# Whole-row first loads, a later projection and a longer warm-up in a four-layer adapted MLP kernel

## What was changed

x is loaded by one transfer that is issued first, and all weights by transfers of two units in whole rows (8 KB a partition), also the first ones. x is split ahead of the weights, in other parts. The projection and the first adds move from behind rows 1 and 2 to behind rows 2 and 3 (counted from 0). 44 warming matmuls instead of 18 run ahead of the first row. The gather of `agu` waits for unit 2.

```diff
-X_PARTS = [(0, 1), (1, 3), (3, 5), (5, 8)]
-W_PARTS = [(0, 0, 2), (0, 2, 4), (0, 4, 6), (0, 6, 8), (1, 0, 4), (1, 4, 8), (2, 0, 8), (3, 0, 8)]
+X_PARTS = [(0, 1), (1, 2), (2, 4), (4, 6), (6, 8)]
+W_PARTS = [(0, 0, 1), (0, 1, 2), (0, 2, 4), (0, 4, 8), (1, 0, 4), (1, 4, 8), (2, 0, 8), (3, 0, 8)]
...
-FIRST_ADD = 2
-WARM_UP = 18
+FIRST_ADD = 3
+WARM_UP = 44
...
         def _(sp):
-            def load_x(n):
-                k = slice(*X_PARTS[n])
-                sp.dma_start(res[:, k, :], x[:, k, :]).then_inc(x_in[n], 16)
-
-            for n, (u, a, b) in enumerate(W_PARTS):
-                c = slice(a * P, b * P)
-                sp.dma_start(raw_unit(u)[:, c], weights[u // 2][:, u % 2 * UNIT + a * P:u % 2 * UNIT + b * P]
-                             ).then_inc(first_in[n], 16)
-                if n == 0:
-                    load_x(0)
-                if n + 1 < len(X_PARTS):
-                    load_x(n + 1)
-            sp.wait_ge(x_split, len(X_PARTS))
-            for u in range(2 * EARLY - 2, 2 * EARLY):
-                sp.dma_start(raw_unit(u), weights[u // 2][:, u % 2 * UNIT:(u % 2 + 1) * UNIT]
-                             ).then_inc(first_in[len(W_PARTS) + u % 2], 16)
-            for q in range(EARLY, N_LOADS):
+            sp.dma_start(res[:], x).then_inc(x_in, 16)
+            for q in range(N_LOADS):
...
             gather(G_B0, b_raw[0:GRP], b0)
+            pool.wait_ge(split_done, split_count(2))
             gather(G_AGU, agu_raw[:], agu)
...
+            for n in range(len(X_PARTS)):
+                first_x_hi(n)
             for n in range(len(W_PARTS)):
                 first_hi(n)
-                if n == 0:
-                    first_x_hi(0)
-                if n + 1 < len(X_PARTS):
-                    first_x_hi(n + 1)
                 if W_PARTS[n][0] == 2:
                     a0_hi()
...
+            for n in range(len(X_PARTS)):
+                first_x_lo(n)
+                if n == 2:
+                    find_rows()
             for n in range(len(W_PARTS)):
                 first_lo(n)
-                if n == 0:
-                    first_x_lo(0)
-                    find_rows()
-                if n + 1 < len(X_PARTS):
-                    first_x_lo(n + 1)
...
-                if m == 1:
+                if m == FIRST_ADD - 1:
                     pe.wait_ge(factor_done, F_A0)
```

More of the change, by code:

```diff
@@ L36 @@
 N_LOADS = (N_UNITS + 1) // 2
-EARLY = 3
 RAWS = 3
@@ L178, in adapted_layers @@
         bias_mask_in = sem("bias_mask_in")
-        x_in = [sem(f"x_in{k}") for k in range(len(X_PARTS))]
-        first_in = [sem(f"first_in{n}") for n in range(len(W_PARTS) + 2)]
+        x_in = sem("x_in")
         raw_in = [sem(f"raw_in{s}") for s in range(RAWS)]
@@ L410, in unit_hi @@
                 s, q = (u // 2) % RAWS, u // 2
[L411 to L414, removed]
+                act.wait_ge(raw_in[s], 16 * (q // RAWS + 1))
                 if u == U_DT:
@@ L426, in first_hi @@
                 c = slice(a * P, b * P)
-                act.wait_ge(first_in[n], 16)
+                act.wait_ge(raw_in[u // 2], 16)
                 rounded(whi[:, u, c], raw_unit(u)[:, c]).then_inc(hi_done, 1)
@@ L485, in first_x_hi @@
                 k = slice(*X_PARTS[n])
-                act.wait_ge(x_in[n], 16)
+                act.wait_ge(x_in, 16)
                 rounded(xhi[:, k, :], res[:, k, :]).then_inc(x_hi, 1)
+            for n in range(len(X_PARTS)):
+                first_x_hi(n)
             for n in range(len(W_PARTS)):
                 first_hi(n)
-                if n == 0:
-                    first_x_hi(0)
-                if n + 1 < len(X_PARTS):
-                    first_x_hi(n + 1)
                 if W_PARTS[n][0] == 2:
```

## The program it belongs to

```python
x = x + x @ W.T + b + (x @ A0[i0]) @ B0[i0] * 2
gate = x @ Wg.T + 0.5 * (x @ Ag[i1].T) @ Bg[i1].T       # 2752 wide
up   = x @ Wu.T + 0.5 * (x @ Au[i1].T) @ Bu[i1].T
h    = silu(gate) * up
x = x + h @ Wd.T + 0.5 * (h @ Ad[i1].T) @ Bd[i1].T
x = x + (x @ B2[i2].T) @ A2[i2].T
x = x + (x @ B3[i3].T) @ A3[i3].T
```

## Where the time went without the edit

| | us |
|---|---|
| median of 3 runs (all: 245.81, 248.24, 274.82) | 248.24 |
| time of the profiled execution | 246.98 |
| span of its slowest core | 245.2 |
| spans of its 8 cores | 240.2 to 245.2 |
| TensorE matmuls busy | 229.9 (94%) |
| TensorE weight loads busy (beside the matmuls) | 203.4 (83%) |
| VectorE busy | 161.4 (66%) |
| ScalarE busy | 128.9 (53%) |
| share of TensorE in the chain that ended last | 86% |

### One profiled run, no edit

How to read it: one execution, slowest core, us unless ns; L and a number is a source line. 1 busy time by engine, 2 the same in 40 slices (tenths; PEclk the granted TensorE clock), 3 DMA queues, 4 the chain that set the end, 5 groups by cost and what they waited for, 6 DMA issues and landing times.

```text
span 245.2 us, 3483 instructions; the slowest of 8 cores (240.2 to 245.2 us)
## 1 busy us (share of the span) xinstructions
PE 229.9 (94%) x1352; PEld 203.4 (83%) x1352; DVE 161.4 (66%) x253; ACT 128.9 (53%) x213; POOL 19.8 (8%) x34
## 2 busy tenths in 40 slices
PE   7179999999999999999999999999999999999980
PEld 6168889888888888988888988888988888888970
DVE  1346899579866677657888657866856565565223
ACT  3345665468755567545777547755744433333010
POOL 8220110004410100000200000000000000000000
PEclk9659999999999999999999999999999999999996
DMA  5999665535995565453596544544574445600005
GB/s 79 203 297 333 204 228 193 195 151 193 289 314 215 174 234 184 183 180 108 190 291 229 182 168 138 179 174 170 187 262 171 174 171 179 242 11 0 0 0 174
DMA packets 8768, 44.43 MB, mean 181 GB/s; under 512 B 1104, under 2 KB 2016, under 8 KB 4528
## 3 DMA queue, kind: packets, MB, share of 16 engines
q1 hardware_dynamic: 7632, 40.37, 48.8%
q0 software_dynamic: 1120, 3.84, 5.4%
HBM read 43.16 MB, written 1.05 MB: 180 GB/s over the span
## 4 chain that ended last, share of the span: by engine, by line
PE 86%; DMA 4%; SPq 4%; DVE 2%; ACT 1%; issue 0%; DVEq 0%
PE acc L776 82%; DMA raw<-in_weights 4%; PE proj L776 4%; SPq L265 2%; SPq L261 1%; DVE res L769 1%; DVE b_first L548 1%; ACT whi L342 0%; DVE wlo L539 0%; ACT rows_hi L342 0%; DVEq L111 0%; DVE r L631 0%; DVE r_uv L631 0%; DVE rows_sum L627 0%
## 5 line engine op out<-in xcount | busy, mean ns | idle before, releaser
L776 PE MATMUL acc<-x_both,whi 128*128 128x512 f32 (+1 forms) x424 | 147.5, 390 | 6.9 <-DVE x_both L539 6.9
L776 PE MATMUL acc<-x_both,wlo 128*128 128x256 f32 x408 | 115.3, 283 | 0.0
L539 DVE TENSOR_TENSOR wlo<-raw,whi 128x1024 fp32r<-128x1024 f32 (+2 forms) x76 | 88.7, 1167 | 29.3 <-ACT whi L342 29.3
L776 PEld LDWEIGHTS acc<-x_both,whi 128*128 128x128 f32 x424 | 79.6, 190 | 22.4 <-issue 7.7
L342 ACT ACTIVATE whi<-raw 128x1024 fp32r<-128x1024 f32 (+2 forms) x76 | 76.5, 1007 | 18.4 <-PE acc L776 13.4
L776 PEld LDWEIGHTS acc<-x_both,wlo 128*128 128x128 f32 x408 | 78.3, 192 | 1.3
L776 PE MATMUL acc<-act_both,whi 128*128 128x512 f32 (+1 forms) x189 | 59.6, 370 | 0.0
L776 PE MATMUL acc<-act_both,wlo 128*128 128x256 f32 x168 | 47.0, 280 | 0.0
L776 PEld LDWEIGHTS acc<-act_both,whi 128*128 128x128 f32 x189 | 34.1, 188 | 5.8
L776 PEld LDWEIGHTS acc<-act_both,wlo 128*128 128x128 f32 x168 | 31.7, 189 | 0.1
L342 ACT ACTIVATE x_both<-res 128x256 fp32r<-128x256 f32 (+2 forms) x20 | 9.2, 461 | 38.5 <-DVE res L654 16.7
(11 more groups left out here) (109 smaller groups left out, 137.4 us busy)
## 6 DMA issues: line engine op xcount, KB each, us to landing
raw<-in_weights SPq DMA_DIRECT2D x33, 1024.0 KB, 6.1
raw<-in_weights SPq DMA_DIRECT2D x4, 512.0 KB, 8.5
out_y<-res SPq DMA_DIRECT2D x3, 256.0 KB, 3.3
raw<-in_weights SPq DMA_DIRECT2D x4, 128.0 KB, 8.1
res<-in_x SPq DMA_DIRECT2D x2, 256.0 KB, 7.8
raw<-in_weights SPq DMA_DIRECT2D x2, 256.0 KB, 8.9
raw<-in_last_weights SPq DMA_DIRECT2D x1, 512.0 KB, 3.5
res<-in_x SPq DMA_DIRECT2D x1, 384.0 KB, 10.0
```

The costliest lines, as they stand in the source:

```text
L539: return nc.vector.tensor_tensor(dst, src, hi.bitcast(F32), ALU.subtract)
L776: return pe.matmul(dst, stationary, moving, start=start, stop=stop)
```

## A guess before measuring

TensorE was taken to set the end: row 7 ends at 39.1 us against 41.2 us, a gain of 2.1 us less some tenths. From the profiled 246.98 us and the 248.24 us median that gave 245.6 us, range 243 to 249 us.

## Measured

Run time went up by 1.5%.

The change made the kernel slower: 250.2 us median (249.83 to 277.55, 9 runs) against 246.25 us for the kernel before (245.81 to 274.82, 9 runs, the first three among them). The ratio is 1.0149, 95% interval 1.0123 to 1.0174, so about 3.7 us. One run of each kernel lies near 275 us; the comparison leaves both out.

A forecast was written before the change was run, and what follows sets the result against it.

The forecast's parts named there:

- The wait behind the fourth row: Ahead of row 4: all adds come first and unit 4's low part follows the first sum; a new wait of 2.1 us.
- The clock behind the wait: Rows 4 to 7: no fall of the clock was priced; row 4 starts at 27.4 us, row 7 ends at 39.1 us.
- Warming until 11.2 us: Ahead of row 0: 44 warming matmuls at 0.222 us each end at 11.2 us and keep the clock up.
- The first two units of weights near 10 us: Early loads: whole rows move about 300 GB/s, so x is there near 6 us and two units near 10 us.
- Row 0 at the full clock: First row of tiles: starts at 11.2 us, when warming ends, at the full clock; one row takes about 2.9 us.
- The early gain: Rows 0 to 3 and the projection: faster loads and longer warming let them end at 24.9 us.
- The base of the forecast: Time of the kernel before: the profiled 246.98 us and the median of 248.24 us, from which the gain was taken.
- strongest way to the other side: Early loads: low rate, first units at 14 us or later, wait still paid; 249 us, no chance of its own given.
- The stages behind: After row 7: bound by TensorE, they keep the gain of 2.1 us, less some tenths for late blocks.

## Looking back

### Why the prediction was wrong

The forecast was 245.6 us, within 243 to 249 us; the kernel took 250.2 us, 1.5% slower than before. The main cause of the loss is that the first adds, which close the sums of the rows of tiles, stand behind row 3 instead of row 2. With the projection and the adds alone put back behind rows 1 and 2 the kernel took 247.13 us, so their place accounts for 3.1 of the 3.7 us. It costs in two ways: TensorE waits until VectorE has summed row 0 and split the weights of row 4 (unit 4), and on five of eight cores TensorE's clock falls to half behind that wait.

The forecast had priced that wait. What failed is that it let TensorE run at the full clock from row 0 to row 7, and that it had the first weights there too early. It let row 7 end at 39.1 us; on the slowest core it ended at 44.56 us. Of these 5.5 us, 1.9 are the late start of row 0 (13.12 instead of 11.2 us), 1.5 the rows 0 to 3 with the projection and the first add (15.6 instead of 14.1 us, row 0 at half the clock), 0.15 the wait, and 1.9 the rows 4 to 7 (13.57 instead of 11.7 us). Step by step:

- **The wait behind the fourth row** was forecast as a new cost of 2.1 us behind the first add. It is 2.25 us on the slowest core (TensorE idle for 1.91 us of it). That step was right.
- **The clock behind the wait** was not in the sum at all; this is the failed step that belongs to the main cause. The prediction let rows 4 to 7 run at the full clock once the engine was warm. In fact the granted clock was 0.66 between 30 and 35 us on the slowest core, and the rows took 13.57 us there against 11.91 us on a core whose clock stayed up. With the wait filled by 16 matmuls that compute nothing, all eight cores took 11.90 to 11.99 us and the kernel 248.95 us, 1.4 us less.
- **Warming until 11.2 us** took the mean of the 18 warming matmuls of the kernel before, 4.00/18 = 0.222 us, for all 44. On the slowest core only the first 13 started 0.21 us apart; the others followed at 0.12 us, and the warming was over at 8.24 us. A mean over a start that runs slowly is no price for what comes later.
- **The first two units of weights near 10 us** was also too early. x was there at 6.6 us, near the forecast, but the first unit only at 12.4 us on the slowest core, although 266 GB/s were moved between 5 and 10 us. With the next load held until the first had landed it was there at 10.5 to 11.5 us, but then the second load was late on half of the cores: 249.93 us, nothing gained.
- **Row 0 at the full clock** followed from those two and fell with them. TensorE stood 4.89 us, row 0 started at 13.12 us, and at a granted clock of 0.62 and 0.70 (10 to 15 and 15 to 20 us) rows 0 to 2 took 10.81 us. With 88 warming matmuls they took 8.32 us and the kernel 249.05 us, 1.0 us less; the early clock is a second cost, not the main one.
- **The early gain** therefore did not come. By the forecast's own figures rows 0 to 2 and the projection end near 22.0 us (24.9 less 2.9 for row 3), some 4 us ahead of the kernel before; that was to pay for the wait and leave 2.1 us. On the slowest cores they were done at 25.80 us, against 25.97 us before. With the adds put back, what is left of the change is 0.6 us slower than before, not faster.

The base of the forecast was also high: it took the median of three runs, 248.24 us, as half of it, and over nine runs the kernel before takes 246.25 us. The prediction's own strongest way to the other side, first units only at 14 us or later with nothing gained and the wait still paid, did name half of this. It put the time at 249 us, since the clock behind the wait is missing there too. The stages behind kept the difference, as forecast: the gate and up stage started 3.4 us later on the slowest core (44.56 against 41.21 us), and its span was 3.4 us longer.

The Trainium skill, page "TensorE: Matmul & The Clock Gate", section "What's actually happening", says that the array's clock has a slow state for an idle engine (1.2 GHz) and a fast one (2.4 GHz) that activity releases. The trace agrees: behind the wait, from 32 to 34 us, the granted clock is 0.50 and a wide matmul takes 0.63 us; once the clock is back it takes 0.40 us, and filling the wait removes the fall.

The Trainium skill, page "DMA: Bandwidth & Descriptors", section "Why a DMA increments its semaphore by 16 and not by 1", says that a transfer runs on up to 16 engines that finish independently, and is complete only when all have. No run here shows single engines; what the page says fits the DMA share, which was down to 0.33 ahead of the landing when nothing was queued behind the load.

### What to carry to other kernels

When a step is moved later, ask which engine gets its next work from it: here the adds, placed behind row 3, kept VectorE from splitting the weights of row 4. A wait of TensorE can cost twice, once by its length and once by the clock behind it; here 1.91 us of standing cost 1.66 us more on the slowest core. When part of a step is a start that runs slowly, price the rest by its own pace. And all cores must be looked at, for the clock fell on five of eight, and the slowest core sets the time.

### What the runs showed of the hardware

- Behind a wait of 1.91 us the clock fell to half (1.2 instead of 2.4 GHz), and not always: with the same wait (1.90 or 1.91 us) on all cores of one execution it fell on five and stayed up on three. In the kernel before with the adds moved, the same wait brought the fall on three cores. What decides is open.
- The granted clock reads 1.00 for the first 10 us on the slowest core, but its warming matmuls started 0.21 us apart up to 4.4 us and 0.12 us apart from then on; on cores 0 and 6 the faster pace came only near 7 us. At the start the matmuls' own times say more than that column.
- On the slowest core a 1 MB load issued at 1.19 us as the second of four landed after 11.2 us, while the first, of the same size, landed in 5.8 us.
- With the second load held, neighbouring cores got it one after the other: in all four pairs of cores the one that issued it 0.2 to 0.9 us sooner had it some 3 to 4 us sooner. That is one execution; the cause is not shown.
